# Transposed low one-hots of the places: two activations on ScalarE in place of one compare on VectorE

## The diff under test

`dst_low_onehot_cols` holds a 1 in row p wherever an edge's low destination is p. It was made on VectorE by one compare of `brl` (the low destinations, spread to all partitions) with the partition's number. Now ScalarE makes it, behind its `places` copy: the square of (low - p), then Relu(1 - square). VectorE's semaphore counts four steps a group instead of five, and a new semaphore `dl` counts ScalarE's two; `lookup`, and the load of the next `brl` into the same buffer, wait for it as well.

```diff
-            pid = sb(st, "partition_ids", [P, 1])
+            pid = sb(st, "partition_ids", [P, 2])
...
                 def spread(g, q, m):
                     if after(g, 2):
-                        hold(sp, r["oh2"], g * 5 - 5)
+                        hold(sp, r["oh2"], g * 4 - 4)
+                        hold(sp, r["dl"], g * 2 - 2)
...
+                TS(pid[:, 0:1], pid[:, 0:1], -1.0, None, ALU.mult).then_inc(r["mask"], 1)
+                nc.vector.memset(pid[:, 1:2], 1.0).then_inc(r["mask"], 1)
...
-                    TS(dlt[:, q, :], brl[:, q, :], pid[:, 0:1], None, ALU.is_equal).then_inc(r["oh2"], 1)
-                    hold(dve, r["oh2"], g * 5 + 3)
+                    hold(dve, r["oh2"], g * 4 + 3)
                     TT(same[:, q, :, :], same[:, q, :, :], before[:, :].unsqueeze(1).to_broadcast([P, J, P]), ALU.mult).then_inc(r["oh2"], 1)
...
                     nc.scalar.activation(cp[:, q, :], pc[:, 0:(J + 1) * NB], ACT.Copy, scale=PLACE).then_inc(r["cp"], 1)
 
+
+                    nc.scalar.activation(dlt[:, q, :], brl[:, q, :], ACT.Square, bias=pid[:, 0:1]).then_inc(r["dl"], 1)
+                    hold(act, r["dl"], g * 2 + 1)
+                    nc.scalar.activation(dlt[:, q, :], dlt[:, q, :], ACT.Relu, bias=pid[:, 1:2], scale=-1.0).then_inc(r["dl"], 1)
+
+                act.wait_ge(r["mask"], 3)
...
                 def lookup(g, q, m):
                     hold(pe, r["cp"], g + 1)
-                    hold(pe, r["oh2"], g * 5 + 5)
+                    hold(pe, r["dl"], g * 2 + 2)
+                    hold(pe, r["oh2"], g * 4 + 4)
```

More of the change, by code:

```diff
@@ L1032, in build @@
             pz = ps(st, "ps_lookup", [P, 512])
-            r = {k: sem(f"place_{k}") for k in ("iota", "oh2", "pc", "cp", "pz", "tz", "rk", "po", "mask")}
+            r = {k: sem(f"place_{k}") for k in ("iota", "oh2", "pc", "cp", "pz", "tz", "rk", "po", "mask", "dl")}
             br_in = [sem("place_spread0"), sem("place_spread1")]
@@ L1087, in _ @@
                 nc.gpsimd.iota(iol[:, :], pattern=[[1, P]], base=0, channel_multiplier=0, allow_small_or_imprecise_dtypes=True).then_inc(s["iota"], 1)
-                nc.gpsimd.iota(pid[:, :], pattern=[[0, 1]], base=0, channel_multiplier=1, allow_small_or_imprecise_dtypes=True).then_inc(s["iota"], 1)
+                nc.gpsimd.iota(pid[:, 0:1], pattern=[[0, 1]], base=0, channel_multiplier=1, allow_small_or_imprecise_dtypes=True).then_inc(s["iota"], 1)
                 for g in range(EARLY):
@@ L1230, in prefix @@
                         hold(pe, r["cp"], g)
-                    hold(pe, r["oh2"], g * 5 + 2)
+                    hold(pe, r["oh2"], g * 4 + 2)
                     nc.tensor.matmul(pc[:, 0:(J + 1) * NB].rearrange("p (a b) -> p a b", b=NB), ident4[:, :],
```

## The computation

```python
neigh_sum = segment_sum(xn[src], dst, 6250)                    # first graph layer
...
e = leaky_relu(a_src[rsrc] + a_dst[rdst], 0.2)                 # router, 131072 edges
ee = exp(e - segment_max(e, rdst)[rdst])
agg = segment_sum(h[rsrc] * (ee / segment_sum(ee, rdst)[rdst]), rdst)
```

## Baseline

| | before |
|---|---|
| time, median of 3 runs | 3144.83 us |
| the profiled execution, and its span | 3145.99 us, 3143.9 us |
| busy share of the span: PE, DVE, ACT, POOL | 72%, 62%, 29%, 67% |
| 600 to 800 us (within the stage): PE, DVE, ACT, POOL busy | 170.88, 172.00, 72.85, 154.33 us |
| 600 to 1600 us: PE `ps_counts` waits for DVE `high_onehot` | 148.8 us, 45 times |
| 600 to 1600 us: DVE `sums` waits for ACT `sum_high` | 48.9 us, 23 times |
| 600 to 1600 us: DVE `edge_place` waits for DVE `rank_before` | 22.7 us, 106 times |
| 600 to 1600 us: DVE compare of line 1138 | 113 times, 484 ns on average |
| last scatter of the first 96 groups starts (POOL) | 1656.48 us |
| last `edge_place` of the stage starts (DVE) | 1674.12 us |

### One profiled run, no edit

One profiled execution on the slowest core, in us unless ns is written; L12 is line 12 of the kernel. 1 busy time (PEld: TensorE's weight loads), 2 busy tenths in 40 slices (PEclk: granted clock), 3 DMA queues, 4 the chain that ended last, 5 costly groups with the idle time before them and its releaser, 6 DMA issues. The chain is left out here.

```text
span 3143.9 us, 52152 instructions
## 1 busy us (share of the span) xinstructions
PE 2278.4 (72%) x16304; PEld 1727.5 (55%) x16304; DVE 1955.0 (62%) x4255; ACT 926.7 (29%) x1591; POOL 2093.0 (67%) x2094
## 2 busy tenths in 40 slices
PE   2888853788888888888884977067766677666773
PEld 1444442556555655556563867056655566555663
DVE  7778777988888888888863348023344433444335
ACT  1334302333333333333330122032233222332222
POOL 0124351777777777777775777677777777777774
PEclk7889855899999999999996995588888888888886
DMA  7502231111111111111115320311222222222222
GB/s 200 176 27 80 57 38 15 39 39 31 41 34 37 30 41 37 37 31 37 39 27 128 82 56 1 60 35 35 44 39 40 39 40 44 39 40 39 40 44 42
DMA packets 193513, 155.56 MB, mean 49 GB/s; under 512 B 95683, under 2 KB 167748, under 8 KB 193239
## 3 DMA queue, kind: packets, MB, share of 16 engines
q1 hardware_dynamic: 116407, 102.27, 12.6%
q0 software_dynamic: 67776, 43.36, 8.2%
q10 hardware_dynamic: 9216, 8.58, 0.9%
HBM read 121.90 MB, written 40.21 MB: 52 GB/s over the span
## 5 line engine op out<-in xcount | busy, mean ns | idle before, releaser
L1012 POOL DMA_INDIRECT router_src_sorted<-edge_src,edge_place x768 | 853.7, 1112 | 268.1 <-issue 247.8
L1623 POOL DMA_INDIRECT gather_rows<-router_table,gather_index x800 | 781.5, 977 | 244.8 <-issue 243.5
L1221 PE MATMUL ps_sums<-x_parts,counts 128*128 128x512 f16 x2450 | 632.2, 398 | 1.7 <-DVE sums L1124 1.7
L1654 PE MATMUL ps_hidden<-x1n_cols,w_sb 128*128 128x256 f32 (+1 forms) x1600 | 399.1, 414 | 302.9 <-ACT hidden L1690 296.9
L1654 PEld LDWEIGHTS ps_hidden<-x1n_cols,w_sb 128*128 128x128 f32 x1600 | 333.6, 214 | 364.5 <-ACT hidden L1690 305.9
L1172 ACT CAST counts<-ps_counts 128x800 f16<-128x800 f32 x400 | 329.3, 825 | 508.1 <-PE ps_counts L1209 507.2
L1221 PEld LDWEIGHTS ps_sums<-x_parts,counts 128*128 128x128 f16 x2450 | 313.8, 142 | 153.6 <-issue 32.0
L1741 DVE TENSOR_TENSOR slot_scores<-node_rows,slot_mask 128x328 f32<-128x328 f32 (+1 forms) x25 | 12.4, 497 | 590.6 <-DMA node_rows<-router_rows_sorted,router_starts 590.6
L1669 PE MATMUL ps_expert_out<-w_sb,hidden 128*128 128x256 f32 x1568 | 357.3, 381 | 0.0
L1209 PE MATMUL ps_counts<-high_onehot,low_onehot 128*128 128x100 bf16 x3200 | 225.7, 217 | 180.7 <-DVE high_onehot L62 177.6
L1669 PEld LDWEIGHTS ps_expert_out<-w_sb,hidden 128*128 128x128 f32 x1568 | 299.7, 191 | 51.0
(11 more groups left out here) (301 smaller groups left out, 3663.9 us busy)
## 6 DMA issues: line engine op xcount, KB each, us to landing
dst_low_spread<-router_dst_low SPq DMA_DIRECT2D x128, 256.0 KB
gather_rows<-router_table,gather_index POOLq DMA_INDIRECT x800, 2.4
router_src_sorted<-edge_src,edge_place POOLq DMA_INDIRECT x768
router_rows_sorted<-gather_rows SPq DMA_DIRECT2D x50, 160.0 KB, 1.8
neighbour_sum<-sums SPq DMA_DIRECT2D x50, 128.0 KB, 2.9
xn_table<-x_rows SPq DMA_DIRECT2D x7, 896.0 KB
x_rows<-x_padded ACTq DMA_DIRECT2D x7, 896.0 KB, 13.7
neigh_rows<-neighbour_sum SPq DMA_DIRECT2D x49, 128.0 KB, 2.1
```

The source lines that it names most:

```text
L1012: nc.gpsimd.indirect_dma_start(SL, bass.IndirectOffsetOnAxis(ap=at_, axis=0), what, None, bounds_check=CHUNKS * ROWS - 1, oob_is_err=False ...
L1221: mm = nc.tensor.matmul(pm[:, j, :], at[:, q, :, j * HB + k], xhl[:, k, :], start=k == 0, stop=k == NB - 1)
L1623: nc.gpsimd.indirect_dma_start(row_buf[:, q, j, :], None, TAB, bass.IndirectOffsetOnAxis(ap=ix[:, c, j:j + 1], axis=0)).then_inc(got[q], 16)
L1654: mm = nc.tensor.matmul(phid[:, g % 4, (t % 2) * W * P:(t % 2) * W * P + n], w1s[:, k, t // FT, (t % FT) * P:(t % FT + 1) * P], XT[:, k, m ...
```

## A guess before measuring

TensorE and VectorE were taken as nearly level within a pair, with a serial chain through ScalarE's `places` and `sum_high` at its end. Sum: 3144.8 + 53 + 6 - 10 = 3194 us, range 3168 to 3214 us.

## Measured

Run time went up by 5.6%.

The kernel after took 3321.49 us (median of 4 runs, 3319.2 to 3324.45) against 3146.22 us before: a ratio of 1.0562, with a 95% interval of 1.0545 to 1.058, or some 175 us more. The profiled execution has a span of 3317.5 us. Nearly all of the time was lost in the stage of the change: VectorE's last `edge_place` there starts at 1844.28 us instead of 1674.12 us, 170 us later, where the whole span is 173.6 us longer.

The account below looks back on a forecast made before the run.

Parts of the forecast that it names:

- four groups of each pair put this into ScalarE's idle time, nearly all of it: On ScalarE, two activations per group, about 2.2 us, were claimed to fit almost wholly into idle time for four groups.
- The delay at the pair's end: The fifth group's activations stand between `places` and `sum_high` on the serial chain: 24 x 2.2 = 53 us more.
- The cost of an activation: On ScalarE, 1024 elements were estimated at 1.0 us, and two dependent activations at about 2.2 us per group.
- What VectorE saves: Without the compare on VectorE, about 0.1 us saved per group, some 0.5 us per pair, 10 us over 24 pairs.
- The counts copies that come late: ScalarE's `counts` copies coming a little late, together with the tail, were to add another 6 us.

## Looking back

### Why the prediction was wrong

The direction was forecast, the size was not: 3194 us, in a range to 3214, against 3321.49 us measured.

- **The step that failed** is that "four groups of each pair put this into ScalarE's idle time, nearly all of it": that the two activations, for four of the five groups that come in a pair of node blocks, cost nothing. ScalarE was idle there, but TensorE needs the result at once, for `lookup`, the products that read these one-hots. I had taken it that a group's `lookup` comes one group after its `prefix` (the products whose sums ScalarE's `places` copies), as the description of the kernel before has it too; that holds for VectorE's `rank`. In TensorE's order `lookup` stands one *round* behind `prefix`, of the 16 rounds of a pair: the stage inserted at round 4 of a pair handles the group whose `prefix` is at round 3 (indices 4 // 3 - 1 and 3 // 3 - 1, both 0); only the fifth group's waits for the next pair. The trace before showed it:

```profile
899.82 0.54 ACT L1188 ACTIVATE places<-ps_places 128x441 f16<-128x441 f32 x1 [1.52 <-PE ps_places L1235]
...
901.39 0.19 PE L1247 MATMUL ps_lookup<-place_base,dst_low_onehot_cols 128*128 128x49 f16 x1
```

  The `places` copy ends at 900.36 us and its `lookup` starts at 901.39, a gap of 1.03 us, and the two activations need 2.28 us behind `places`: 1.25 us too long. **This is the main cause of the measured outcome:** TensorE waits for ScalarE's one-hots ahead of `lookup` four times a pair, 1.55 us each, 133.1 us between 600 and 1700 us. With the same two activations added to the kernel before, compare and all, and no one waiting for them, it took 3213.73 us; making `lookup` wait (and taking the compare off VectorE) is the other 108 us (105 by the ratios). With the compare off VectorE and the activations moved two rounds earlier, so that no one waits for them either, the kernel took 3152.91 us: the wait is what cost.
- **The delay at the pair's end**, where the fifth group's activations hold up ScalarE's `sum_high`, was forecast as 24 x 2.2 = 53 us. With `sum_high` put ahead of the fifth group's activations, the kernel after took 3268.7 us, 52.8 us less (50 us by the ratios). Mechanism and size held.
- **The cost of an activation** was put at 1.0 us; it is 1.14 and 1.15 us. Two of them end 2.28 us after `places` (905.17 to 907.45), against a forecast of 2.2. The Trainium skill, ScalarE: Activation LUTs, section What ACT_TABLE_LOAD costs, gives about 280 ns + 0.833 ns per element where the bias is a per-partition operand, and an overlap of some 93 ns back to back. For 1024 elements that is an estimate of 1133 ns. The trace agrees, with 1140 and 1148 ns, and with the first activation starting 0.11 us before `places` ends.
- **What VectorE saves** was put at 0.1 us a group; it is 0.2 us: the two `same_low` steps, between which the compare stood, start 0.78 us apart, not 0.99, as the second waits 0.10 us for the first where the forecast took 0.20. No run shows a gain in time from it. With the activations moved two rounds earlier VectorE's busy time was 39 us less than before (1915.9 against 1955.0 us), and the kernel still took 3152.91 us, 0.22 to 0.54% over before. Where those last 12 us lie stays open: in its profiled execution, the fastest of its ten, the pairs were as long as before (44.18 against 44.31 us).
- **The counts copies that come late** (ScalarE's `counts`, behind the added work) were put at 6 us with the tail. That was not measured by itself, but a small size fits: with the activations two rounds earlier, two copies stand in a row behind them, and the pairs are no longer.

So of the 175 us some 53 are the pair's end, shown by putting `sum_high` first, and nearly all the rest the wait ahead of `lookup`: with both removed by order alone, at equal work, 169 us come back (165 by the ratios). The two parts do not show side by side in TensorE's waits. Over 23 pairs in the loop, which took 158.9 us more, 92 waits ahead of `lookup` make 143.3 us, and the waits for VectorE's `high_onehot`, at the start and in the middle of a pair, grew by 7.5 us only (150.9 to 158.4 us): while TensorE stands at `lookup`, VectorE runs ahead, and the wait of about 2 us for VectorE in the middle of a pair goes (46 waits for `high_onehot` in 23 pairs before, two a pair; 23 after, one a pair), which hides the 2 us by which the one at the start grew.

The Trainium skill, ScalarE: Activation LUTs, section Rules for kernel authors, would keep `relu`, `max`, `min`, `add` and `mul` on VectorE, as up to about three times faster per element there in bf16 (single-source operations). Here the compare, an operation as simple, took 0.48 us and one activation 1.14 us, 2.4 times as long, which is in line with it. That alone did not decide: with the activations two rounds earlier, the slower engine did the work at a cost of 12 us, and directly behind `places` the same work cost 175 us.

### What to carry to other kernels

Before work goes to an idle engine, find the first reader of its result in the reader's own program order, and measure the gap that the trace leaves between the producer's new place and that reader; idle time of the producer says nothing about it. A stage "one step behind" in a software pipeline must be read by where it is inserted, round by round. And work put behind one result of an in-order engine delays every later result of it: look at what comes next in that engine's queue, and whether the new work can stand in an earlier gap, since its inputs were there long before.

### What the runs showed of the hardware

Waits alike in length left TensorE's clock at different levels. In the kernel before, after a wait of 2.07 us in the middle of a pair, the granted clock was 1.00 from 908.5 to 910 us, and six `ps_sums` products took 1.47 us. With the two activations added to the kernel before, written to a tile that nothing reads, TensorE waited 1.96 us at a like place:

```profile
916.52 0.52 PE L1220 MATMUL ps_counts<-high_onehot,low_onehot 128*128 128x100 bf16 x8 [1.96 <-DVE high_onehot L62]
916.88 2.64 PE L1232 MATMUL ps_sums<-x_parts,counts 128*128 128x512 f16 x6
...
920.74 1.47 PE L1232 MATMUL ps_sums<-x_parts,counts 128*128 128x512 f16 x6
```

In the view of stretches the granted clock there is 1.00 up to the end of the wait, 0.57 from 916.5 to 920 us (0.50 from 917.5 on, the lower of the two levels, 1.2 of 2.4 GHz), and 0.99 behind it. In both kernels TensorE had been busy without a break for over 6 us ahead of the wait, at 1.00. Between 600 and 1600 us that kernel has 0.90 to 0.91 in stretches of 200 us, and the kernel before 0.92 to 0.95; with `sum_high` first it was 0.94 to 0.95. The unread activations cost 73 us, 20 us more than the 53 us of the pair's end. Over 23 pairs with the same 8993 matmuls, TensorE's idle time there is 53.9 us more than before and its busy time 11.1 us more, at a mean granted clock of 0.91 against 0.93. So about half of the 20 us are slower matmuls, for which the clock is the likely reason; no run changed the clock alone.
